# Turn and product of the next batch's merged weights one unit later, the merged layer two units later

**Profiler page.** The page is one execution under the profiler, slowest core; times in us unless marked ns, Lnnn a source line. Parts: engine busy times, 40 slices in busy tenths (PEclk is TensorE's granted clock), DMA queues, the critical chain, the costliest instruction groups (busy, mean ns, idle before and its releaser), DMA issues.

```text
span 507.5 us, 6450 instructions
## 1 busy us (share of the span) xinstructions
PE 493.2 (97%) x2172; PEld 405.8 (80%) x2172; DVE 355.7 (70%) x574; ACT 175.1 (35%) x273; POOL 1.0 (0%) x7
## 2 busy tenths in 40 slices
PE   7799999999999999999999999999999999999997
PEld 7677878788888888878888888878888888888885
DVE  4697996667667787648667598566766764666664
ACT  6464123243442323324443313324344221333330
POOL 0000000000000000000000000000000000000000
PEclk9899999999999999999999999999999999999999
DMA  8631423113131111113232110311313110120001
GB/s 297 285 125 63 167 62 126 63 63 124 63 125 62 45 38 62 62 62 125 74 112 93 72 41 0 124 62 62 120 66 124 63 42 0 63 100 25 0 1 41
DMA packets 10097, 41.94 MB, mean 83 GB/s; under 512 B 1760, under 2 KB 1760, under 8 KB 10080
## 3 DMA queue, kind: packets, MB, share of 16 engines
q1 hardware_dynamic: 8064, 37.27, 20.6%
q10 hardware_dynamic: 2016, 4.46, 2.5%
HBM read 39.62 MB, written 2.10 MB: 82 GB/s over the span
## 4 chain that ended last, share of the span: by engine, by line
PE 85%; DVE 10%; issue 2%; DMA 1%; ACT 1%; SPq 0%; DVEq 0%; ACTq 0%
PE act_ps L203 9%; PE act_ps L205 9%; PE act_ps L204 9%; PE lin_ps L203 9%; PE lin_ps L205 9%; PE lin_ps L204 9%; PE out_ps L205 8%; PE out_ps L204 8%; PE out_ps L203 8%; DVE w_sum L515 1%; DMA w_raw<-w_dram 1%; DVE hid_l L467 1%; DVE hid_h L465 1%; PE aux_ps L203 1%; PE aux_ps L205 1%
## 5 line engine op out<-in xcount | busy, mean ns | idle before, releaser
L397 ACT ACTIVATE act_out<-act_ps 128x512 f32<-128x512 f32 x96 | 57.4, 598 | 258.2 <-PE act_ps L205 250.8
L454 DVE SCALAR_TENSOR_TENSOR hid_f<-act_out,cur_mix,lin_ps 128x512 f32<-128x512 f32 x64 | 47.9, 749 | 82.3 <-PE lin_ps L205 82.3
L467 DVE TENSOR_TENSOR hid_l<-hid_f,hid_h 128x512 fp32r<-128x512 f32 x112 | 77.6, 693 | 3.9
L372 DVE TENSOR_TENSOR ring_l<-raw,ring_h 128x768 fp32r<-128x768 f32 x80 | 76.0, 951 | 0.0
L366 ACT ACTIVATE ring_h<-raw 128x768 fp32r<-128x768 f32 x80 | 66.9, 838 | 0.0
L465 DVE CAST hid_h<-hid_f 128x512 fp32r<-128x512 f32 x112 | 47.9, 427 | 4.6
L203 PE MATMUL act_ps<-x_h,ring_h 128*128 128x512 f32 x128 | 50.7, 396 | 0.0
L203 PE MATMUL lin_ps<-x_h,ring_h 128*128 128x512 f32 x128 | 49.9, 390 | 0.0
L205 PE MATMUL act_ps<-x_l,ring_h 128*128 128x512 f32 x128 | 49.8, 389 | 0.0
L204 PE MATMUL act_ps<-x_h,ring_l 128*128 128x512 f32 x128 | 49.8, 389 | 0.0
L205 PE MATMUL lin_ps<-x_l,ring_h 128*128 128x512 f32 x128 | 49.8, 389 | 0.0
(11 more groups left out here) (178 smaller groups left out, 805.9 us busy)
## 6 DMA issues: line engine op xcount, KB each, us to landing
raw<-w_dram SPq DMA_DIRECT2D x44, 768.0 KB, 4.3
out_dram<-out_sb ACTq DMA_DIRECT2D x8, 256.0 KB, 2.0
x_f<-x_dram ACTq DMA_DIRECT2D x3, 512.0 KB, 4.0
w_raw<-w_dram SPq DMA_DIRECT2D x4, 256.0 KB, 7.2
w_raw<-w_dram SPq DMA_DIRECT2D x2, 512.0 KB, 7.5
x_f<-x_dram SPq DMA_DIRECT2D x1, 512.0 KB, 8.9
const_sb<-consts_dram ACTq DMA_DIRECT2D x1, 258.0 KB, 6.5
out_sb<-consts_dram ACTq DMA_DIRECT2D x1, 256.0 KB, 2.8
```

Source lines behind the costliest of these rows:

```text
L372: eng.tensor_tensor(l, src, h.bitcast(F32), ALU.subtract).then_inc(weight_split, 1)
L397: nc.scalar.activation(act_out[:, par, :], act_ps[par][:, :], ACT.Gelu_apprx_tanh).then_inc(act_done, 1)
L454: ins = nc.vector.scalar_tensor_tensor(out=hid_f[:, par, :], in0=act_out[:, par, :], scalar=cur_mix[:, e:e + 1], in1=lin_ps[par][:, :], op ...
L467: nc.vector.tensor_tensor(hid_l[:, buf, :], hid_f[:, par, :], hid_h[:, buf, :].bitcast(F32), ALU.subtract).then_inc(hid_split, 1)
```

**Starting point.**

- median of 3 runs: 509.11 us
- profiled execution, its own time: 509.69 us
- its span in the trace: 507.5 us
- TensorE busy (PE): 493.2 us, 97%
- VectorE busy (DVE): 355.7 us, 70%
- ScalarE busy (ACT): 175.1 us, 35%
- chain that ended last: PE 85%, DVE 10%, issue 2%

**Computes.**

```python
x = x + einsum('bnt,bot->bno', x, einsum('bg,got->bot', cond, weight * mask)) + bias      # layer 0
x = x + (x @ W_base.T + b_base + lora(x, As, Bs, cond) * 2)                               # layer 1
e = argmax(cond)
x = x + (silu(x @ W_up[e].T + b_up[e]) * (x @ W_gate[e].T + b_gate[e])) @ W_down[e].T + b_down[e]   # layer 2
w, sel = top_k(softmax(cond), 2); w = w / w.sum()
x = x + sum(w[j] * mlp(x, skill[sel[j]]) for j in (0, 1)) + mlp(x, shared)                # layer 3
# mlp(x, g, u, d) = (gelu_tanh(x @ g) * (x @ u)) @ d
```

**Patch.** The turn moves from slot 8 to 9, the product from 10 to 11 and the merged layer from 13 to 15. What ScalarE and VectorE do one or two slots after each moves with it: the store of the turned matrix to slot 10, the addition and the high part of the merged weights to slot 12, their low part to slot 13, and the output of the merged layer to slot 16.

```diff
-AT_W1, AT_TURN, AT_PROD, AT_APP = 1, 8, 10, 13
+AT_W1, AT_TURN, AT_PROD, AT_APP = 1, 9, 11, 15
```

**Effect.** Run time went down by 0.69%.

The changed kernel takes 505.31 us (median of 20 runs, 504.41 to 508.85), the kernel before 509.29 us (median of 20 runs beside them): 4.0 us less, a ratio of 0.9931 with a 95% interval of 0.991 to 0.9952. The 20 runs of the changed kernel lie in two groups, 11 at 504.4 to 505.4 us (mean granted clock 0.996 or 0.997) and 9 at 507.6 to 508.9 us (0.985 to 0.990), and those of the kernel before spread likewise (507.35 to 513.14 us), so that a median of few runs moves with their mixture, and the experiments are read by the lengths of their passes, where the granted clock is 1.00 in all six traces.

What follows compares the result with a forecast made beforehand. The prediction took the kernel to be bound by TensorE. Three merged-layer waits of 1.00 us plus the turn's 0.55 us made 3.5 us, so 509.1 - 3.5 = 505.6 us, range 504.4 to 507.6.

Steps and rivals of the forecast that it cites:

- only TensorE's idle time at the moved products can be won: Whole kernel: TensorE is busy 493.2 of 507.5 us, so only its idle time at the moved products can be won.
- most of the 4.6 us of waits of the turn lies in the lead-in: Turn (L310): 3.67 and 0.35 us waited in the lead-in, which ignores the constants; inside the passes one wait, 0.55 us.
- The merged layer's wait: Merged layer (L337), each pass: TensorE's wait for the weights' low part, 1.00, 0.99 and 1.00 us, goes.
- The turn's wait: Turn in the first pass, where VectorE had come behind: its one wait of 0.55 us goes.
- where a little may come back: First pass, VectorE: split of the next weights ends at 78.05 us, just ahead of TensorE's 78.4 us; some gain may return.
- That layer 2 would not feel it: Start of layer 2: merged layer's output ready at about 122 us, 7 us before layer 2 began at 129.62 us.
- The way to no gain that the prediction feared most: Near layer 2: VectorE's four output operations (2.9 us) delay splits or hidden tiles 1.2 us or more a pass; 509 to 510 us.
- The sum: Whole kernel: 3 x 1.00 + 0.55 = 3.5 us won, so 509.1 - 3.5 = 505.6 us.

**Why the prediction was right, and where a term was off.**

The forecast was 505.6 us (504.4 to 507.6), faster; measured were 505.31 us. A pass is the work on one batch, 28 slots of one unit each (18 products of TensorE, 4.08 us); three passes prepare the merged weights of the next batch.

The main cause of the gain is one wait in each of three passes: TensorE reached the merged layer's third pair of products before VectorE had made the low part of the merged weights, which stood behind a hidden tile and a split weight in VectorE's order. In the first pass TensorE had nothing to do from 98.09 us to 99.09 us, and VectorE began the low part at 98.61 us. Taking that wait away is worth 1.27 us a pass, 3.8 us of the 4.2 us by which the passes became shorter. With the merged layer alone moved, they became 3.77 us shorter. With no product moved but the low part made earlier on VectorE, they became 3.79 us shorter. With turn, product and merged layer all moved by one slot, so that the distance stayed, the three waits of 1.0 us stayed as well and only 0.43 us was won.

- **That only TensorE's idle time at the moved products can be won:** right for the place, too narrow for the size. All of the gain in the passes came from waits of the moved products, with the same 6450 instructions, but the idle time that went was 3.5 us by the brackets and the passes lost 4.2 us.
- **That most of the 4.6 us of waits of the turn lies in the lead-in, which takes its places by itself:** right. 3.7 us is still waited there after the change.
- **The merged layer's wait, 3 x 1.00 us:** the mechanism was right, the term too small. It took the bracket of idle time as the cost. From its first to its last product, start to start, the merged layer went from 3.83 to 2.56 us, 1.27 us a pass. The bracket counts from the modelled end of the last matmul, and leaves out 0.16 us by which matmuls overlap and 0.11 us by which the first pair behind the wait is slower. The Trainium skill describes the first part (TensorE: Matmul & The Clock Gate, "Step-by-step: what each phase is for"): the drain of one matmul overlaps the fill of the next, which a single isolated one cannot hide. The trace agrees in that each product of the dense stream starts before the one ahead of it has ended: 0.39 us long, 0.23 us apart. The ends are modelled, so the 1.27 us and the 0.11 us are measured from starts, and the 0.16 us rests on the modelled ends.
- **The turn's wait, 0.55 us:** it went, and was worth 0.71 us by starts (73.31 to 74.25 us where 0.23 us is usual). But 0.27 us came back at once, in slot 8 itself: the first product of that slot now stood where the turn had waited, and the split of its weights on VectorE ended at 73.26 us, 0.04 us after the 73.22 us at which the product was due. That it waited for this split is inferred from these times. The prediction had named a split of weights as where a little may come back, but the one for slot 9, where nothing was lost. The net was 0.44 us: by so much the three passes were longer with the merged layer alone moved than with all three steps moved.
- **That layer 2 would not feel it:** right. Its input, the merged layer's output, was ready 7.75 us early, where 7 us were forecast. The way to no gain that the prediction feared most, VectorE's four operations on that output delaying the split weights and hidden tiles of layer 2, did not show with the merged layer at slot 15. With it at slot 17 a pass is 0.77 us longer, and there by one direct wait of TensorE for the input (0.5 us of idle time), with no wait for a tile that queues on VectorE.
- **The sum:** 3.5 us forecast, 4.2 us in the passes, 4.0 us between the medians. The merged layer's term was 0.8 us too small and the turn's 0.1 us too large. The total came within 0.3 us, closer than the gain did; this is in part luck, as the 20 runs of the changed kernel lie between 504.41 and 508.85 us.

**What to carry to other kernels.**

Count a producer's distance in the order of the engine that makes the tile: here one slot of distance was short by 1 us because the tile stood last in its slot, and moving it ahead of the slot's other work gained as much as moving the consumer by two slots. When the schedules of all engines hang on the same constants, moving producer and consumer together can keep the wait, as moving all by one slot did here; it is the distance that has to change. A step that waits has a window, with its producer on one side and its own consumer on the other: with the merged layer at slot 15 there are 2.6 us and 7.75 us of room, and slot 17 is already past the end.

**What the runs showed of the hardware.**

- The three waits seen in a dense stream of matmuls each cost more than their idle time: 1.27 us for a bracket of 1.00 us; 0.71 us for one of 0.55 us, up to the next start alone; 0.77 us a pass for one of 0.47 us. A short wait can leave no bracket at all, as at the first product of slot 8 after the change, which started 0.18 us late (0.41 us behind the one before it, where 0.23 us is usual) with no idle time shown; only the weight load's row shows it, as 0.43 us of "issue".
- The lead-in's clock differs from run to run. The stretches 15 to 20 and 20 to 25 us of the kernel after and of the kernel with the merged layer at slot 17 (us, busy us and instructions of each engine, granted clock, DMA share, GB/s):

```profile
15.00:20.00 5.00, 4.95 (x23) 4.24 (x23) 1.84 (x5) 2.56 (x7) 0.00 (x0) 0.66 1.03 429
20.00:25.00 5.00, 4.42 (x20) 3.37 (x20) 3.67 (x8) 2.54 (x4) 0.00 (x0) 1.00 0.25 100
```

```profile
15.00:20.00 5.00, 5.00 (x16) 4.20 (x16) 1.79 (x5) 2.51 (x7) 0.00 (x0) 0.50 1.02 426
20.00:25.00 5.00, 5.00 (x17) 4.23 (x17) 2.15 (x5) 0.80 (x2) 0.00 (x0) 0.50 0.21 87
```

  A granted clock of 0.50 is the lower of the two levels, 1.2 GHz. In both runs TensorE had been nearly idle from 12 to 15 us (0.41 and 0.66 us busy), waiting for the masked sum. In the one it was at full clock from 20 us on, in the other it stayed at the lower level through 25 us, and the passes began 3.4 us later. Both kernels have the same lead-in, so this is not of the change; what decides how long it lasts, no run here shows.
